# Rank of the threshold and split of the row maxima on GpSimd instead of VectorE

### Which function is being tuned?

```python
q, k, v = ...                                  # 16 heads of 16, rope on q and k
dots = jnp.einsum('bthd,bsd->bths', qi, ki)    # 4 index heads of 64
idx_scores = (jax.nn.relu(dots) * wi[:, :, :, None]).sum(axis=2)
masked_scores = jnp.where(causal[None], -jnp.inf, idx_scores)
_, top_idx = jax.lax.top_k(masked_scores, 128)
allow = ...                                    # True at top_idx
scores = jnp.einsum('bthd,bshd->bhts', q, k) / jnp.sqrt(16)
attn = jax.nn.softmax(jnp.where(allow[:, None], scores, -jnp.inf), axis=-1)
x = x + jnp.einsum('bhts,bshd->bthd', attn, v).reshape(b, s, 256) @ w_o.T
x = x + ffn(layernorm(x))                      # three cycles of a four-layer net
```

### Which lines change?

GpSimd gets two functions: `set_rank` (the two small operations that find the rank) and `split_maxima`. In its program `set_rank(u + 1)` stands at the last count of tile u+1, and `split_maxima(u)` behind all events of step u. VectorE waits for `ranked` instead of `counted`, closes the maxima with one operation, and picks the last two ranks with two multiply-accumulates instead of two products and a reduction.

```diff
                     scores, rest = sc[:, u % 2, 0:n], work[:, 0:n]
-                    dve.wait_ge(counted, COUNTS * nth(u))
+                    dve.wait_ge(ranked, nth(u))
                     if u >= 1:
                         dve.wait_ge(filled["mask"], u)
 
-                    link(dve.tensor_scalar(rank[:], f[:, u % 2:u % 2 + 1], -0.5, (2 * TOPK - n) / 2, ALU.mult, ALU.add))
-                    link(dve.tensor_scalar(is_rank[:], ranks, rank[:, 0:1], None, ALU.is_equal))
...
                     for a in range(2):
-                        link(dve.tensor_tensor(picked[:, a, :], is_rank[:], best[:, a:a + RANKS], ALU.mult))
-                    link(dve.tensor_reduce(last2[:], picked[:], AX.X, ALU.add))
-
+                        links[0] += 1
+                        dve.scalar_tensor_tensor(picked[:, a, :], is_rank[:], 1.0, best[:, a:a + RANKS], ALU.mult, ALU.mult,
+                                                 accum_out=last2[:, a:a + 1]).then_inc(chain, 1)
+                    dve.wait_ge(chain, links[0])
...
-                def split_maxima(u):
+                def close_maxima(u):
 
                     dve.wait_ge(taken["max"], st.slot[("max", u, H - 1, len(st.parts(u)) - 1)][1])
-                    last = mx[:, 0, :]
+                    if u >= 1:
+                        dve.wait_ge(msplit_done, u)
                     if len(st.parts(u)) == 2:
-                        link(dve.tensor_tensor(mall[:], mx[:, 0, :], mx[:, 1, :], ALU.max))
-                        last = mall[:]
-                    link(dve.tensor_scalar(mrem[:], last, -1.0, None, ALU.mult))
-                    if u >= 1:
-                        dve.wait_ge(m_turned, u)
-                    for r in range(PARTS - 1):
-                        link(dve.tensor_copy(msplit[:, r, :], mrem[:]))
-                        link(dve.tensor_tensor(mrem[:], mrem[:], msplit[:, r, :], ALU.subtract))
-                    dve.tensor_copy(msplit[:, PARTS - 1, :], mrem[:]).then_inc(msplit_done, 1)
+                        dve.tensor_tensor(mall[:], mx[:, 0, :], mx[:, 1, :], ALU.max).then_inc(maxima_done, 1)
+                    else:
+                        dve.tensor_copy(mall[:], mx[:, 0, :]).then_inc(maxima_done, 1)
...
+                def set_rank(u):
+
+                    n = st.width(u)
+                    pool.wait_ge(counted, COUNTS * nth(u))
+                    link(pool.tensor_scalar(rank[:], f[:, u % 2:u % 2 + 1], -0.5, (2 * TOPK - n) / 2, ALU.mult, ALU.add))
+                    pool.tensor_scalar(is_rank[:], ranks, rank[:, 0:1], None, ALU.is_equal).then_inc(ranked, 1)
+
+                def split_maxima(u):
+
+                    pool.wait_ge(maxima_done, u + 1)
+                    if u >= 1:
+                        pool.wait_ge(m_turned, u)
+                    links[0] += 1
+                    pool.tensor_scalar(mrem[:], mall[:], -1.0, None, ALU.mult).then_inc(pool_chain, 1)
+                    pool.wait_ge(pool_chain, links[0])
+                    for r in range(PARTS - 1):
+                        link(pool.tensor_copy(msplit[:, r, :], mrem[:]))
+                        link(pool.tensor_tensor(mrem[:], mrem[:], msplit[:, r, :], ALU.subtract))
+                    pool.tensor_copy(msplit[:, PARTS - 1, :], mrem[:]).then_inc(msplit_done, 1)
+
                 for e in st.dots(0) + st.dots(1):
                     sum_heads(*e)
                 if st.tile(0):
                     set_range(0)
+                    set_rank(0)
                 for u in range(NT):
                     for e in st.plan[u]:
                         if e[0] == "d":
                             sum_heads(u + 2, *e[1:])
                         elif e == ("c", 2):
                             set_range(u + 1)
+                        elif e == ("c", COUNTS - 1):
+                            set_rank(u + 1)
+                    split_maxima(u)
```

More of the change, by code:

```diff
@@ L516, in attention @@
         consts_set, bad_done, long_way = sem("consts_set"), sem("bad_done"), sem("long_way")
+        ranked, maxima_done = sem("ranked"), sem("maxima_done")
         summed, causal_done, chain = sem("summed"), sem("causal_done"), sem("chain")
@@ L744, in _ @@
                     if u < NT:
-                        split_maxima(u)
+                        close_maxima(u)
                 norm(st.n - 1)
```

### What does the profiler show before the change?

The page is one execution under the profiler, slowest core; times in us unless marked ns, Lnnn a source line. Parts: engine busy times, 40 slices in busy tenths (PEclk is TensorE's granted clock), DMA queues, the critical chain, the costliest instruction groups (busy, mean ns, idle before and its releaser), DMA issues. The chain is left out here.

```text
span 2459.4 us, 28328 instructions
## 1 busy us (share of the span) xinstructions
PE 1888.0 (77%) x9164; PEld 712.3 (29%) x9164; DVE 1389.4 (56%) x3176; ACT 1550.7 (63%) x2876; POOL 590.8 (24%) x738
## 2 busy tenths in 40 slices
PE   3834677778888789995834777878888789995997
PEld 2511122222322223333511222222322223333333
DVE  4506688677788780004416687778788770005445
ACT  1318888777677845662328888677788836663443
POOL 2603333333334000002613343334334000000000
PEclk9965688898899999997965687898899999997998
DMA  2782001100200000002881002000200000002002
GB/s 67 130 145 30 15 3 22 29 3 3 36 11 1 1 1 18 1 1 68 156 131 18 14 5 28 21 3 3 38 9 1 1 2 18 1 1 87 0 1 69
DMA packets 77565, 73.19 MB, mean 30 GB/s; under 512 B 6960, under 2 KB 74800, under 8 KB 77408
## 3 DMA queue, kind: packets, MB, share of 16 engines
q1 hardware_dynamic: 77408, 71.29, 15.4%
HBM read 45.52 MB, written 25.17 MB: 29 GB/s over the span
## 5 line engine op out<-in xcount | busy, mean ns | idle before, releaser
L821 ACT ACTIVATE prob<-ring 128x1024 f32<-128x1024 f32 (+3 forms) x640 | 552.3, 891 | 366.8 <-PE ring L953 366.2
L677 DVE CUSTOM_DVE_ANT_0 work<-ring,work 128x1024 bf16<-128x1024 f32 (+7 forms) x768 | 667.0, 909 | 163.0 <-PE ring L1014 159.6
L952 PE MATMUL ring<-Q,K 99*128 99x512 bf16 (+3 forms) x1280 | 465.2, 372 | 79.4 <-ACT prob L821 32.9
L1014 PE MATMUL ring<-K,Q 96*128 96x512 bf16 (+3 forms) x1280 | 376.0, 387 | 144.8 <-DVE mx L677 45.9
L953 PE MATMUL ring<-maskT,hide 128*128 128x512 fp8e4 (+3 forms) x1280 | 461.3, 369 | 0.0
L786 POOL TENSOR_TENSOR sc<-sc,relu 128x512 f32<-128x512 f32 (+3 forms) x234 | 262.6, 1122 | 477.9 <-DVE relu L666 356.6
L966 PE MATMUL pO<-prob,V 128*32 128x512 f32 (+3 forms) x2560 | 315.6, 568 | 19.3 <-ACT prob L821 19.3
L896 ACT ACTIVATE unread<-sc,small 128x256 fp8e4<-128x256 f32 (+14 forms) x240 | 301.2, 1255 | 7.8
L952 PEld LDWEIGHTS ring<-Q,K 99*128 99x128 bf16 x1280 | 130.9, 103 | 368.8 <-ACT prob L821 159.2
L1014 PEld LDWEIGHTS ring<-K,Q 96*128 96x128 bf16 x1280 | 93.9, 101 | 486.0 <-DVE mx L677 188.6
L942 PE MATMUL ring<-kiT,qi_t 64*128 64x512 f32 (+3 forms) x624 | 190.1, 693 | 42.9 <-DMA qi_t<-qi_scratch 18.6
(11 more groups left out here) (163 smaller groups left out, 2197.7 us busy)
## 6 DMA issues: line engine op xcount, KB each, us to landing
qk_parts<-stage SPq DMA_DIRECT2D x16, 768.0 KB, 7.6
K<-qk_parts SPq DMA_DIRECT2D x48, 256.0 KB, 11.2
Q<-qk_parts SPq DMA_DIRECT2D x48, 256.0 KB, 10.9
xn<-x_dram SPq DMA_DIRECT2D x8, 512.0 KB, 6.4
qi_scratch<-qi SPq DMA_DIRECT2D x8, 512.0 KB, 9.2
xg<-x_dram SPq DMA_DIRECT2D x8, 512.0 KB, 3.9
x_scratch<-xg SPq DMA_DIRECT2D x8, 512.0 KB, 2.9
x<-x_scratch SPq DMA_DIRECT2D x8, 512.0 KB, 5.6
```

What stands on the lines that cost most here:

```text
L677: dve.tensor_tensor_reduce(out=junk[:, c % 2, 0:w], in0=view(key, w), in1=bias[:, k * PW:k * PW + w], scale=1.0, scalar=-3.0e38, op0=ALU.a ...
L821: act.activation(prob[:, (2 * n + p) % 4, :, c0:GW], ring[slot][:, :, c0:GW], ACT.Exp, scale=float(DK) ** -0.5).then_inc(taken["exp"], 1)
L952: pe.matmul(r[:, a, c0:GW], K99[:, h, j * P:(j + 1) * P], Q99[st.side(g)][:, h, c0:GW], start=True, stop=False)
L1014: mm = pe.matmul(r[:, c // 512, 0:cw], Q99[st.side(g)][0:KR, h, t * P:(t + 1) * P], K99[0:KR, h, k * PW + c:k * PW + c + cw], start=True, ...
```

### How fast was the old version?

| | before |
|---|---|
| median of 3 runs | 2449.01 us (2444.07 to 2453.35) |
| span of the profiled execution | 2459.4 us |
| TensorE (PE) busy | 1888.0 us, 77% |
| ScalarE (ACT) busy | 1550.7 us, 63% |
| VectorE (DVE) busy | 1389.4 us, 56% |
| GpSimd (POOL) busy | 590.8 us, 24% |

### Faster or slower?

Slower: a run takes 1.6% more time than it did.

The changed kernel takes 2493.82 us, the median of four runs (2487.5 to 2502.9), against 2451.18 us before (2444.07 to 2455.31): a ratio of 1.0162, 95% interval 1.0121 to 1.0204. It is slower by 42.6 us. The two profiled executions lie closer together, 2485.6 and 2459.4 us, as the one before happened to be slower than any of the four timed ones; one execution moves by several us, so rows are read for where the time goes and medians for how much.

A forecast was written before the change was run, and what follows sets the result against it. The prediction took a loop over several engines, not VectorE alone, as the bound. It summed 20 us lost and 8 gained to plus 12, kept 8, and forecast 2457 us, 2438 to 2475 in 8 of 10 cases.

The forecast's parts named there:

- The direction and the mechanism: GpSimd's in-order program puts the split behind the next step's last count, stalling ScalarE at the turned maxima; net 8 us slower.
- The early steps: Four steps of each batch element: some 1.8 us of stall on ScalarE at the turned maxima, about 14 us lost.
- The later steps: Beyond the early steps, only the group ends (4 us) and the rank's extra time (2 us) were counted as losses.
- three group ends of each element: Where TensorE waits for the split: 0.7 us more at each, 4 us lost in all.
- 2 us in all for the rank: In the 11 ScalarE-bound steps the rank on GpSimd takes an extra 0.25 us each, adding 2 us.
- The gain: VectorE loses about 1.6 us of work a step, 48 in all; counted in some five of thirty steps, about 8 us.
- net 12 us: 20 us lost against 8 gained; 8 of the 12 kept, since the following range wait takes up some stall.
- The rival: With attention running, ScalarE and TensorE have slack: 1.6 us return in twelve steps, stall hides, about 2435 us; chance of faster 0.20.

### Why was the prediction wrong?

**The main cause.** The three-part split of the maxima on GpSimd makes the kernel slower. It is six operations, and some 23 of the 32 times it ran, the maxima were ready first and it began only behind the rank, and so behind ScalarE's last count. TensorE's turn of the maxima, ScalarE's copy of them and the next step's attention stand behind it. With the split alone back on VectorE the kernel took 2454.64 us, 1.000 times the time before (0.9978 to 1.0022), against 1.0162 with the whole change. It takes both the place and the length: with the split on VectorE but TensorE's turn waiting for the rank the ratio was 1.0018; with GpSimd doing the split ahead of the rank 1.0020; with the order kept and one of three parts computed 1.0038; with the split on GpSimd and no rank there 1.0046. ScalarE's wait ahead of its copy goes roughly with it: 36.5 us in the changed kernel, and in these five 0.7, 3.4, 4.5, 10.4 and 8.8 us.

**The direction and the mechanism were right.** It was forecast that GpSimd's order puts the split behind the last count, that ScalarE would stall at the copy of the turned maxima, and that the kernel would be slower, by about 8 us at 2457, though its own chances put no real change ahead of a loss (0.42 against 0.38). It was slower by 42.6.

**The early steps were sized fairly.** The forecast took 1.8 us of stall on ScalarE in four steps of each batch element, 14 us. In the third step the copy came 3.03 us behind the last count where it had been 0.99. ScalarE's four stalls ahead of the copy measured 2.03, 2.02, 1.94 and 2.67 us in the first element and the same to 0.02 us in the second. TensorE's check of the selection, a product that VectorE waits for once a step, came 2.0 us late in step 2, 4.1 in step 3 and 9.1 in step 4 (116.35 us from the element's start in place of 107.26): 18 us in both elements. The last 5.0 us hold two of the stalls. The second of these delays the DMA of the maxima into the queries, and TensorE's first attention pair begins 3.8 us after the copy in both kernels.

**The later steps are the step that failed.** They were to lose 0.7 us at three group ends of each element and 2 us in all for the rank (eleven times 0.25 us would have been 2.8), about 6; every other later step was put at nothing, without a reason. But the split was late there too. Alone it takes 1.9 us on GpSimd, counted from the operation on VectorE that closes the maxima, where VectorE took 1.22 for its split. The four splits that stand ahead of steps 5 to 8 in the first batch element end 2.9 to 5.2 us after the start of that operation, as each waits for the count and the rank, and three of them are then held by VectorE's own selection. ScalarE stood 19.2 of its 36.5 us in these later steps, at 1.2 to 1.4 us ahead of each of steps 5 to 8.

The 18 us of the early steps leave some 25 us of the medians' 42.6. The profiled pair shows 12 of them: from the check of step 4 to that of step 15 it lost 10.1 us in the first element and 1.6 in the second (6.9 and 2.2 us of this by step 8), and a position so late moves by some 6 us between executions. With the rank back on VectorE and the split left on GpSimd the early steps lost nothing, and the kernel still took 1.0046 times as long (1.0016 to 1.0075), about 11 us more: this is what the longer chain and its hold cost in the later steps without the wait for the rank. The hold was not foreseen at all.

**The gain did not come.** Eight us were to come back from VectorE's shorter chain, in five of thirty steps. VectorE's work fell by 57.9 us, but its waits ahead of the selection and for TensorE's check rose by 105. Even without the split's cost nothing is left of a gain: with the rank on GpSimd and the multiply-accumulates alone the ratio was 1.000, and with the split ahead of the rank, where VectorE keeps its shorter work (1332.3 us busy), 1.0020. Keeping 8 of the forecast's net 12 us, on the ground that a later wait would take up stall, was wrong too; in the early steps the stall came through whole.

**The rival.** It was held possible that ScalarE and TensorE have slack in the attention, so that VectorE's shorter work comes back and the stall hides, at 2435 us. Neither happened: that run with the split ahead of the rank has the shorter work and is no faster than the kernel before, and in the changed kernel ScalarE waited in the attention steps as well.

**What stays open.** The hold and the length of the chain were not taken apart. With only the first part computed both shrink (holds from 21 to 10 us), and with the split ahead of the rank both the late start and the hold go. Moving the turn behind four events in place of one brought only some 5 us (2488.65 us), because TensorE's next turn then waited 42.6 us for ScalarE's copy (13.5 in the changed kernel), although ScalarE's own wait ahead of that copy fell from 36.5 to 14.4 us. So the stall's share in the later steps rests on the waits and not on a run that removes it alone. The two profiled executions account for 26.2 us of the 42.6; the rest lies in the differences between executions, and no row shows where.

### What carries over to other kernels?

Before moving a small chain to an idle engine, ask who takes its result and what stands ahead of it in the new engine's list: busy time saved on an engine that waits anyway can come back as waiting, as all of it did here, while latency added on the way to two busy engines can be paid step after step. Of two small jobs on one in-order engine, put first the one whose inputs are ready first and whose result others wait for; here swapping that order alone gave back 1.4 of the 1.6%. Then look at whether the long instruction that the second job releases blocks the first.

### What did the runs show of the hardware that was not expected?

Small GpSimd operations stood still while VectorE ran a `scalar_tensor_tensor` with two inputs in SBUF. In the changed kernel 22 operations of 128 x 16 elements took 0.35 to 2.11 us in place of 0.20 to 0.26, and each ended 0.05 to 0.12 us after that instruction; with the split done ahead of the rank, so that the two never met, none of 192 took over 0.28 us. The Trainium skill, "SBUF — State Buffer", section "SBUF: two separate sides", says that GpSimd shares a pair of ports with VectorE as an exclusive lock, and that a VectorE operation with two SBUF inputs which starts first keeps it for the whole instruction against a GpSimd operation that reads SBUF. The traces agree, with 1.61 us of hold beside an instruction of 1.63 us. Eighteen operations of the split that started 0.04 to 0.15 us ahead of such an instruction kept their 0.20 to 0.26 us. Beside `MAX8`, which has one input, five GpSimd operations kept their 0.20 and 0.22 us.

A chain of dependent operations on 16 columns advanced by 0.28 us an operation on GpSimd (547.89, 548.17, 548.45) and by 0.21 us on VectorE before (268.44, 268.65, 268.86).
